# Computing a mixture of experts by blocks of chosen pairs in place of all experts for all tokens

## The diff under test

The first mixture computes only the 4096 chosen pairs of a token and an expert. While attention runs on batch b, the routing of earlier batches is made: the normalised rows are put into a payload buffer (128 values, the pair's weight, the pair's number), the logits are taken in f32, VectorE finds the two highest with `max` and `max_index`, small products with a triangle of ones give each pair its rank among those of its expert, and GpSimd scatters the rows of the payload by index into a table in HBM, where each expert has room for 2048 rows. Routing of one batch spreads over the next two batches, with two payload buffers. The table is filled with empty rows at the start (8.5 MB). When six batches are counted, VectorE makes a list of the first 16 blocks of 128 rows (expert and place of each); the other 23 are listed when all eight are counted. The 39 blocks are then computed in one unrolled pipeline: load the block (15 buffers), transpose, split into high and low parts, up product with 512 columns of the expert's weights, read at an address from a register, SiLU and product, two transposes back, down product, scaling by the pair's weight, and a scatter by index of 128 answers into a second table in HBM (four buffers). At the end both answers of each token are loaded and added to x. Biases go in as a fourth product of the up and a first of the down product. The weight splits of the second mixture move from the first mixture into the decoder.

```diff
+ROW = D + 2
+BLK = 128
+CAP = B * N
+EB = CAP // BLK
+NB1 = 16
+NB = (2 * B * N + E * (BLK - 1)) // BLK
+NB2 = NB - NB1
+SPARE = 8
+SKIP = 1 << 30
+XBUF, YBUF = 15, 4
...
+                if hp == 0 and routed == 2:
+                    pe.wait_ge(s("v_done"), b * (PAIRS // 2) + 1)
+                    pe_route_ranks(pe, b - 2, bV, 32)
+                if hp == 0 and final:
+                    pe_counts(pe, bV, 64)
+                if hp == 6 and routed:
+                    pe.wait_ge(s("v_done"), (b + 1) * (PAIRS // 2))
+                    pe_route_logits(pe, b - 1, bV)
                 if first and hp == 0:
...
+                if hp == 7 and routed:
+                    route_choice(pool, b - 1)
+                if hp == 0 and routed == 2:
+                    pool_route_weight(pool, b - 2)
+                if hp == 1 and routed == 2:
+                    route_slots(pool, b - 2, PAY[odd], PIDX[odd])
+                if 2 <= hp < 6 and routed == 2:
+                    pool_route_scatter(pool, b - 2, hp - 2, odd)
...
+        def pool_route_scatter(pool, r, j, odd):
+            t, w = divmod(j, 2)
+            waits_alone(pool, s("fill_done"), (s("pick_chain"), (r + 1) * PC), at=16)
+            pool.indirect_dma_start(out=XG, out_offset=bass.IndirectOffsetOnAxis(PIDX[odd][:, t, w:w + 1].bitcast(u32), 0),
+                                    in_=PAY[odd][:, t, w, :], in_offset=None).then_inc(s(f"xg_done{odd}"), 16)
...
+        def block_loads(sp):
+            for i in range(NB):
+                if i == 0:
+                    sp.wait_ge(s("table_chain"), TC)
+                    for k in range(2):
+                        sp.wait_ge(s(f"xg_done{k}"), 16 + 16 * QB * 6)
+                if i == NB1:
+                    sp.wait_ge(s("table_chain"), 2 * TC)
+                    for k in range(2):
+                        sp.wait_ge(s(f"xg_done{k}"), 16 + 16 * QB * B)
+                g = sp.value_load(TG[0:1, i:i + 1], min_val=0, max_val=E * EB + SPARE - 1)
+                if i >= XBUF:
+                    sp.wait_ge(s(f"y_stored{i % YBUF}"), 16 * ((i - XBUF) // YBUF + 1))
+                sp.dma_start(XB[i % XBUF], XG[ds(g * BLK, BLK), :]).then_inc(s(f"in_loaded{i % XBUF}"), 16)
...
+        def answer_loads(eng, w):
+            for k in range(YBUF):
+                eng.wait_ge(s(f"y_stored{k}"), 16 * len(range(k, NB, YBUF)))
+            for k in range(CHUNKS):
+                eng.dma_start(YL[w][k].rearrange("p (t d) -> p t d", d=D),
+                              YD[w * CAP + k * W:w * CAP + (k + 1) * W, :].rearrange("(t p) d -> p t d", p=128)
+                              ).then_inc(s(f"in_loaded{k}"), 16)
...
+        def pe_block_x(pe, i):
+            pe.wait_ge(s(f"in_loaded{i % XBUF}"), 16 * (i // XBUF + 1))
+            at_least(pe, s("lo_done"), i - 1)
+            pe.transpose(bX[i % 2][:, 0:BLK], XB[i % XBUF][:, 0:D], ident[:, :]).then_inc(s("xt_ready"), 1)
...
+        def pe_block_up(pe, i, e):
+            pe.wait_ge(s("lo_done"), i + 1)
+            at_least(pe, s("act_done"), i - 1)
+            w = ds(e * 2 * H, 2 * H)
+            for k, (l_, r_) in enumerate(((XH, W1HI[0]), (XL, W1HI[0]), (XH, W1LO[0]))):
+                pe.matmul(bU[i % 2][:, :], l_[i % 2], r_[:, w], start=k == 0, stop=False)
+            pe.matmul(bU[i % 2][:, :], SEL, BIAS1[:, ds(e * 2 * H, 2 * H)], start=False, stop=True).then_inc(s("up_ready"), 1)
...
+        def pe_block_turn(pe, i):
+            pe.wait_ge(s("act_done"), i + 1)
+            at_least(pe, s("atc_done"), i - 1)
+            for j in range(2):
+                l = pe.transpose(bH[i % 2][:, j * BLK:(j + 1) * BLK], ACTB[i % 2][:, j * BLK:(j + 1) * BLK], ident[:, :])
+            l.then_inc(s("at_ready"), 1)
...
+        def pe_block_down(pe, i, e):
+            pe.wait_ge(s("atc_done"), i + 1)
+            at_least(pe, s("yo_done"), i)
+            pe.matmul(bY[:, 0:D], SEL, BIAS2[:, ds(e * D, D)], start=True, stop=False)
+            for j in range(2):
+                l = pe.matmul(bY[:, 0:D], ATC[i % 2][:, j * BLK:(j + 1) * BLK], W2S[0][:, ds(e * 2 * D + j * D, D)],
+                              start=False, stop=j == 1)
+            l.then_inc(s("yp_ready"), 1)
...
+        def pe_blocks(pe):
+            expert = []
+            def load(i):
+                if i < NB:
+                    if i in (0, NB1):
+                        pe.wait_ge(s("table_chain"), TC if i == 0 else 2 * TC)
+                    expert.append(pe.value_load(TE[0:1, i:i + 1], min_val=0, max_val=E - 1))
+            last = B - 1
+            load(0)
...
+            for i in range(NB + 2):
+                if 0 < i < NB:
+                    load(i + 1)
+                    pe_block_up(pe, i, expert[i])
+                if i + 2 < NB:
+                    pe_block_x(pe, i + 2)
+                if 1 <= i <= NB:
+                    pe_block_turn(pe, i - 1)
+                if i == 3:
+                    pe_route_transposed(pe, last, bR, 0, PAY[1])
+                if i == 4:
+                    pe_route_logits(pe, last, bR)
+                if i == 5:
+                    pe_route_ranks(pe, last, bR, 32)
+                    pe_counts(pe, bR, 64)
+                if i >= 2:
+                    if i == 2:
+                        pe.wait_ge(s("ot_done"), B * PAIRS)
+                    pe_block_down(pe, i - 2, expert[i - 2])
...
+        def act_blocks(act):
+            last = B - 1
+            def hi(i):
+                act.wait_ge(s("xt_ready"), i + 1)
+                at_least(act, s("up_ready"), i - 1)
+                act.activation(XH[i % 2], bX[i % 2][:, 0:BLK], ACT.Copy).then_inc(s("hi_done"), 1)
+            def silu(i):
+                act.wait_ge(s("up_ready"), i + 1)
+                at_least(act, s("act_done"), i - 1)
+                act.activation(SILU[i % 2], bU[i % 2][:, 0:H], ACT.Silu).then_inc(s("sil_done"), 1)
+            def turned(i):
+                act.wait_ge(s("at_ready"), i + 1)
+                at_least(act, s("yp_ready"), i - 1)
+                act.activation(ATC[i % 2], bH[i % 2][:, 0:H], ACT.Copy).then_inc(s("atc_done"), 1)
+            def answer(i):
+                act.wait_ge(s("yp_ready"), i + 1)
+                at_least(act, s(f"y_stored{i % YBUF}"), 16 * (i // YBUF))
+                act.activation(YO[i % YBUF], bY[:, 0:D], ACT.Copy, scale=XB[i % XBUF][:, D:D + 1]).then_inc(s("yo_done"), 1)
+            hi(0)
+            act_out(act, last, PAIRS - 2)
+            hi(1)
+            silu(0)
+            act_out(act, last, PAIRS - 1)
+            for i in range(NB + 2):
+                if 0 < i < NB:
+                    silu(i)
+                if i + 2 < NB:
+                    hi(i + 2)
+                if 1 <= i <= NB:
+                    turned(i - 1)
+                if i >= 2:
+                    answer(i - 2)
+                if i == 3:
+                    act_route_copy(act, last, bR[:, 0:N])
...
+        def dve_blocks(dve):
+            last = B - 1
+            def lo(i):
+                dve.wait_ge(s("hi_done"), i + 1)
+                dve.tensor_tensor(XL[i % 2], bX[i % 2][:, 0:BLK], XH[i % 2].bitcast(f32), ALU.subtract).then_inc(s("lo_done"), 1)
+            def gated(i):
+                dve.wait_ge(s("sil_done"), i + 1)
+                at_least(dve, s("at_ready"), i - 1)
+                dve.tensor_tensor(ACTB[i % 2], bU[i % 2][:, H:2 * H], SILU[i % 2], ALU.mult).then_inc(s("act_done"), 1)
+            lo(0)
+            dve_probs(dve, last, PAIRS - 1)
+            lo(1)
+            dve_bias(dve, last)
+            for i in range(NB):
+                gated(i)
+                if i + 2 < NB:
+                    lo(i + 2)
+                if i == 0:
+                    dve_tail(dve, last)
+                    dve_stats(dve, X, last * QB, QB, G_ATT + last, (s("tail_done"), B))
+                if i == 1:
+                    dve_route_slots(dve, last - 1, bR, N + D)
+                    route_slots(dve, last - 1, PAY[0], PIDX[0])
+                if i == 2:
+                    dve_route_rows(dve, last, 1)
+                if i == 4:
+                    dve_route_choice(dve, last, bR)
+                    route_choice(dve, last)
+                if i == 6:
+                    dve_route_slots(dve, last, bR, 32)
+                    route_slots(dve, last, PAY[1], PIDX[1])
+                    dve_table_counts(dve, 1, bR, 64)
+                if 6 <= i < 9:
+                    dve_table(dve, 1, i - 6)
...
+        def pool_blocks(pool):
+            last = B - 1
+            def scatter(i):
+                pool.wait_ge(s("yo_done"), i + 1)
+                pool.indirect_dma_start(
+                    out=YD, out_offset=bass.IndirectOffsetOnAxis(XB[i % XBUF][:, D + 1:D + 2].bitcast(u32), 0),
+                    in_=YO[i % YBUF], in_offset=None, bounds_check=2 * CAP - 1, oob_is_err=False
+                    ).then_inc(s(f"y_stored{i % YBUF}"), 16)
+            pool_route_weight(pool, last - 1)
```

(114 more changed lines are left out.)

429 lines of the change are left out of this document (298 added, 131 removed).

## The computation

```python
# first layer: 16 heads of 64, causal, queries from the normalised x, keys and values from ctx
x = x + tanh(g_xattn[0]) * L0_xattn(layernorm(x), ctx, ctx, ...)
x = x + tanh(g_ffn[0]) * L0_ffn(layernorm(x), W1, b1, W2, b2, Wr, br)   # D 128, H 256, E 8, K 2

def L0_ffn(x, W1, b1, W2, b2, Wr, br):
    xf = x.reshape(-1, 128)                                  # 2048 tokens
    logits = xf @ Wr + br
    topk_val, topk_idx = top_k(logits, 2)
    scores = softmax(topk_val)
    h = einsum('nd,edh->enh', xf, W1) + b1[:, None, :]       # all experts
    a, g = split(h, 2, axis=-1)
    out_e = einsum('enh,ehd->end', silu(a) * g, W2) + b2[:, None, :]
    gathered = take_along_axis(out_e.transpose(1, 0, 2), topk_idx[:, :, None], axis=1)
    return sum(gathered * scores[:, :, None], axis=1)

# second layer: a decoder block (causal self-attention, attention to ctx, feed-forward), then a second mixture
x = x + tanh(g_xattn[1]) * L1_xattn(layernorm(x), ctx, ...)
x = x + tanh(g_ffn[1]) * L1_ffn(layernorm(x), ...)
```

## The kernel as it stood

| | |
|---|---|
| time, median of 3 | 749.39 us (748.99 to 749.55) |
| profiled execution: its own time | 749.17 us |
| its span in the trace | 747.2 us |
| granted TensorE clock, mean | 0.987 of full speed |
| PE busy | 675.0 us (90%) |
| DVE busy | 481.1 us (64%) |
| ACT busy | 335.4 us (45%) |
| POOL busy | 217.5 us (29%) |
| HBM read, written | 12.88 MB, 1.05 MB |

### One profiled run, no edit

How to read it: one execution, slowest core, us unless ns; L and a number is a source line. 1 busy time by engine, 2 the same in 40 slices (tenths; PEclk the granted TensorE clock), 3 DMA queues, 4 the chain that set the end, 5 groups by cost and what they waited for, 6 DMA issues and landing times. The chain is left out here.

```text
span 747.2 us, 15057 instructions
## 1 busy us (share of the span) xinstructions
PE 675.0 (90%) x4697; PEld 558.5 (75%) x4697; DVE 481.1 (64%) x1877; ACT 335.4 (45%) x958; POOL 217.5 (29%) x384
## 2 busy tenths in 40 slices
PE   2979999999999999879999999978898798999997
PEld 2757777777777777658888888856765587888886
DVE  3565656565666666556676767578854787576655
ACT  2646666666666666632332333245643222222221
POOL 4244434444434343410201113002555332000000
PEclk9999999999999999999999999989999999999999
DMA  7004000000000000000000001010000000000000
GB/s 225 18 23 141 14 9 14 7 14 7 17 4 21 0 14 2 16 1 1 14 15 15 14 0 44 1 57 1 1 1 1 0 1 8 8 1 14 0 16 14
DMA packets 17467, 14.47 MB, mean 19 GB/s; under 512 B 1624, under 2 KB 14480, under 8 KB 17424
## 3 DMA queue, kind: packets, MB, share of 16 engines
q1 hardware_dynamic: 14880, 12.62, 5.9%
q10 hardware_dynamic: 2544, 1.31, 0.6%
HBM read 12.88 MB, written 1.05 MB: 19 GB/s over the span
## 5 line engine op out<-in xcount | busy, mean ns | idle before, releaser
L427 ACT ACTIVATE ARENA<-ARENA,NEGM 128x128 f32<-128x128 f32 (+1 forms) x256 | 114.0, 446 | 99.8 <-DVE NEGM L516 99.8
L558 POOL TENSOR_SCALAR ARENA<-ARENA,RCP 128x128 f32<-128x128 f32 (+1 forms) x256 | 106.7, 436 | 172.4 <-DVE RCP L538 172.4
L848 PEld LDWEIGHTS bank<-W2S,ARENA 128*128 128x128 f32 x1024 | 123.4, 192 | 4.8
L848 PE MATMUL bank<-W2S,ARENA 128*128 128x128 f32 x1024 | 125.1, 276 | 0.0
L802 DVE SCALAR_TENSOR_TENSOR ARENA<-bank,WSL,ARENA 128x128 f32<-128x128 f32 x240 | 67.6, 344 | 50.0 <-PE bank L848 49.9
L833 PE MATMUL bank<-XTHI,SPLITS 128*128 128x512 f32 (+1 forms) x256 | 89.4, 411 | 8.0 <-DVE ARENA L750 8.0
L906 ACT ACTIVATE ARENA<-bank,COLS 128x512 f32<-128x512 f32 x64 | 44.0, 688 | 95.1 <-PE bank L833 94.9
L906 ACT ACTIVATE ARENA<-bank 128x512 f32<-128x512 f32 x64 | 38.2, 598 | 105.0 <-PE bank L833 103.2
L516 DVE CUSTOM_DVE_ANT_0 ARENA<-bank,MB 128x128 f32<-128x128 f32 (+1 forms) x256 | 75.6, 351 | 14.3 <-PE bank L265 14.2
L244 PEld LDWEIGHTS bank<-SPLITS 128*128 128x128 f32 x384 | 50.0, 190 | 26.6 <-issue 25.9
L290 PE MATMUL bank<-ARENA 128*64 128x256 f32 (+1 forms) x512 | 55.7, 337 | 15.6 <-DVE ARENA L434 13.6
(11 more groups left out here) (187 smaller groups left out, 1222.2 us busy)
## 6 DMA issues: line engine op xcount, KB each, us to landing
W1RAW<-in_L_ffn_W SPq DMA_DIRECT2D x8, 256.0 KB, 2.6
CS<-in_ctx SPq DMA_DIRECT2D x8, 128.0 KB, 2.1
X<-in_x ACTq DMA_DIRECT2D x4, 256.0 KB, 10.7
W1RAW<-in_L_ffn_w_gate SPq DMA_DIRECT2D x8, 128.0 KB, 2.1
W1RAW<-in_L_ffn_w_up SPq DMA_DIRECT2D x8, 128.0 KB, 2.2
out_x<-X SPq DMA_DIRECT2D x4, 256.0 KB, 2.3
RAW<-in_L_xattn_Wq SPq DMA_DIRECT2D x2, 256.0 KB, 6.4
RAW<-in_L_xattn_Wk SPq DMA_DIRECT2D x2, 256.0 KB, 7.8
```

The source lines that it names most:

```text
L427: act.activation(SP[k][:, c:c + w], SP[k][:, c:c + w], ACT.Exp, bias=NEGM[k][:, i:i + 1], scale=-1.0, accum_out=RSUM[k][:, i:i + 1]).then_ ...
L558: last = pool.tensor_scalar(SP[k][:, c:c + w], SP[k][:, c:c + w], RCP[k][:, i:i + 1], 1.0, ALU.mult, ALU.mult)
L848: l = pe.matmul(P[4 + e % 2][:, t * D:(t + 1) * D], HT[e % 2][:, j, t * T:(t + 1) * T], W2S[m][:, (2 * e + j) * D:(2 * e + j + 1) * D], st ...
```

## Expected

The first mixture was taken as bound by TensorE. 749.4 - 162.6 + 109 (blocks) + 12 (attention) + 3 (pipeline fill) + 12 (end) + 3 (weight splits) = 726; with block 0 overlapping attention's end 723 us, range 695 to 752.

## On the chip

The kernel now needs 1.6% less time.

The kernel with blocks takes 737.08 us (736.97 to 737.84, 4 runs) against 749.47 us (748.99 to 749.56, 4 runs) beside it: a ratio of 0.9835, 95% interval 0.9815 to 0.9855. It is faster, by 12.4 us where 26 were forecast. The profiled execution's span is 735.2 us against 747.2.

The account below looks back on a forecast made before the run.

Parts of the forecast that it names:

- the mixture itself would shrink most: First mixture: 162.6 us for all eight experts go; 39 blocks at 2.8 us, 109 us, take their place.
- the 0.7 us added on top: Blocks of the first mixture: estimate of 2.8 us a block over TensorE's 2.1, for register read, scatter and hand-overs among three engines.
- attention would cost 12 us more: Attention: transposes, logits and ranks of each batch on the busy TensorE add some 1.5 us for each of eight batches.
- the scatter on GpSimd was the danger: Blocks: scatter by index holds GpSimd 4 us each, four answer buffers pace all 39, 156 us; kernel about 770 us.
- the other side: Strongest rival, no chance given: GpSimd's scatter at 4 us a block paces the blocks, making the kernel about 770 us.
- TensorE paces the blocks: Blocks: TensorE's products take about 2.1 us each, a floor of 82 us for 39; ScalarE needs under 1.5 us.
- the end would cost 12 us: After the blocks: TensorE stands still while last answers go out, 2 MB return, then update, statistics and normalisation; 12 us more.
- the moved weight splits would cost 3 us: Decoder: weight splits moved there on GpSimd, 1.3 + 0.6 us each, may delay it by 3 us.

## Afterwards

### Why the prediction was right in direction and wrong in size

The forecast was 723 us, within 695 to 752, so a gain of 26 us. The kernel took 737.1 against 749.5 us: faster, but by 12.4 us, less than half of what was forecast. That the time lies within the range is luck: attention cost 28.5 us more than forecast, and only because the mixture gave 22.4 us more did it not come to about 759 us. Point by point:

- **That the mixture itself would shrink most: right, and by more than forecast.** All eight experts for all tokens took 162.6 us, the 39 blocks take 86.6; forecast was 109. The sum of TensorE's products, 2.1 us a block, was the good estimate (1.96 in the later blocks, 2.2 over all), and the 0.7 us added on top for hand-overs, reading the expert number and the scatter was mostly not needed. (The 32 steps of about 4.5 us that the forecast gave the old mixture make 144 us; its mean was 5.1. The sum used the measured 162.6.) Three stages of a block run at once, and the scatter of 128 rows holds GpSimd for 0.98 us.
- **That attention would cost 12 us more: wrong, it costs 40.5, and this is the step that failed.** The forecast counted the products added on TensorE, 1.5 us per batch, TensorE being the busiest engine there (50.5 to 52.4 of 55 us). These were sized about right (1.8 us measured). The work added on VectorE had no term at all, and no reason was given; VectorE was busy 23 of 37 us per batch. It isn't free where it was put. For each pair of heads VectorE takes the maxima, ScalarE then makes the exponentials, VectorE then the reciprocal and copies, and only then the next maxima: a loop in which each of the two idles while the other works. The change put its VectorE work between copies and maxima, so it lengthened the loop about one to one: the pair with the split of the bias rows, 1.9 us of work, takes 6.66 us instead of 4.55. A batch takes 42.2 us instead of 37.0, the six batches with this work 32.2 us more together, and the last one, which also makes the list of blocks, 11.6 us more.
- **Main cause, shown:** with the same work on every engine, but VectorE's new jobs placed in its wait for the exponentials, the kernel took 700.5 us, 36.6 less; a batch fell to 38.4 us and the first block came 34.5 us earlier, 6.0 us later than the old mixture's start in place of 40.5. With only the split of the bias rows moved it took 721.8 us, 15.3 less. That split is 1.9 us of VectorE work once per batch, twice in the last, and has nothing to do with routing. So the gain of 12 us in the trace is 76 us from computing only chosen pairs, less 40.5 us of a stretched attention, most of which is the place of VectorE's work and not its amount, less 23.5 us behind the blocks.
- **That the scatter on GpSimd was the danger: not at 4 us a block, as the other side had it.** It holds GpSimd for 0.98 us. With each routing scatter made twice, attention grew by 2.1 us for 24 more scatters, no more than it varies. Among the first fifteen blocks, where the last two batches are still routed, eight more made the stage 11.2 us longer in the slowest of five executions (the median of the kernel rose by 10 us).
- **That TensorE paces the blocks: in the later ones, and only just.** There it is busy 45.1 of 45.2 us. Without the bias product of each up projection (0.23 us) the period of these blocks fell from 1.96 to about 1.86 us, but the whole stage by 0.2 us only, and the kernel took 735.2 us.
- **That the end would cost 12 us: 17.6.** The last scatter's bar in the trace ends at 454.1 us, the loads of the answers are issued at 455.4, the first chunk is there at 459.9, and the decoder's first transposes of it start at 465.3. So far the forecast was near: 13.4 us of standing still. The rest stands behind VectorE's order: it updates and measures all four chunks before it takes the decoder's first maxima, whose scores were done at 469.1 us; it reaches them at 475.3. With two chunks put off the decoder's probabilities came 5.7 us sooner after the blocks, but the rest of the kernel took 5.1 us longer, since the same work then held up the next units; the kernel took 734.3 us, 2.8 less, and in the trace it was 1.9 us ahead already at the last down product, before anything that was changed. So another order here is not shown to give anything. (The forecast also said that some 4 us of update, statistics and normalisation stood there already before. The only wait of that size in the trace before, 4.59 us, is for ScalarE's exponentials; the decoder's transposes followed the last down product within 0.1 us.)
- **That the moved weight splits would cost 3 us: 5.9 in the rest of decoder and second mixture.** How much of it is theirs wasn't tried.

The order of VectorE at the end (timeline of DVE after): the normalisation of the second unit, then the first maxima.

```profile
473.96 1.40 DVE L1455 TENSOR_SCALAR ARENA<-X,MV,RSTD 128x128 f32<-128x128 f32 x4
475.29 0.28 DVE L1481 CUSTOM_DVE_ANT_0 ARENA<-bank,TRI 128x128 f32<-128x128 f32 x1
```

The Trainium skill, page "Perfetto Trace Analysis", section "Optimizing Scalar/DVE Operations", says that ScalarE and VectorE may cause bubbles on other engines without being saturated, and that breaking up instructions may then help. The trace agrees with the first part (in a batch of attention VectorE is busy 27.2 of 42.2 us, and TensorE idle 5.8 where it was 2.4 before); what helped here was the place of the instructions, unbroken.

What stays open: why the last batch and the start of the blocks gave back 10.4 us, where 6 was expected, when VectorE's work was moved; how the 2.5 us of each of the first fifteen blocks divide among the last products of attention, the routing of the last two batches and GpSimd, which goes there from scatter to scatter without waiting for work; and what holds the later blocks right behind TensorE.

### What to carry to other kernels

An engine's idle share says nothing on whether work put there is free: find the loop that goes through the engine, and see in which of its gaps the engine waits. Work placed in the gap cost little here (0.2 us for the split of the bias rows, in a gap of 2.5 us); the same work placed behind the gap was paid in full (2.1 us). When two engines alternate, the time from one iteration's first instruction to the next is the number to compare, iteration by iteration, before and after.

### What the runs showed of the hardware

A scatter by index of 128 rows of 512 or 520 bytes held GpSimd for 0.98 to 1.08 us in the mean, 0.3 us from one to the next where they queue. The loads that wait for the last one to be stored were issued 1.3 us after its bar ended (454.1 to 455.4 us). The Trainium skill, page "Perfetto Trace Analysis", section "DMA Instruction — SWDGE (GPSIMD)", says that the bar of such a transfer ends when its descriptors are written and not when the data has moved; the trace agrees.

Matmuls that read the expert's 512 columns at an address from a register ran back to back at the pace of those with a fixed address: 0.23 us from one 512-column product to the next in the block at 439 us, as in the first mixture before.

After 13.4 us without a product the granted clock was 0.58 of full speed, near the lower of its two levels, while the decoder's first eight score products ran (466.4 to 469.1 us): they took 2.66 us where the same eight took 1.58 us at 485 us, at a granted clock of 1.00.
